# Gate weights fetched early into a shared buffer, and two more edge blocks moved beside the first attention

**Trace summary.** How to read it: one execution, slowest core, us unless ns; L and a number is a source line. 1 busy time by engine, 2 the same in 40 slices (tenths; PEclk the granted TensorE clock), 3 DMA queues, 4 the chain that set the end, 5 groups by cost and what they waited for, 6 DMA issues and landing times. The chain is left out here.

```text
span 4196.3 us, 74122 instructions
## 1 busy us (share of the span) xinstructions
PE 3931.6 (94%) x21542; PEld 3103.7 (74%) x21543; DVE 2689.6 (64%) x6459; ACT 1962.6 (47%) x3120; POOL 1636.5 (39%) x1585
## 2 busy tenths in 40 slices
PE   0699899999999999799999789999999999999999
PEld 0355576667777676587788668888888888888888
DVE  7555566666666666587788566566665656565655
ACT  5444323323222322232322266666666666666666
POOL 2466677777777777477777100000000000000000
PEclk9999999999999999899999889999999999999999
DMA  7666444444444443455555320000000000000000
GB/s 251 205 204 206 152 128 129 139 130 129 130 135 128 137 130 117 132 181 169 174 179 180 96 77 21 11 20 10 20 10 20 10 20 10 20 10 16 14 10 18
DMA packets 250551, 407.06 MB, mean 97 GB/s; under 512 B 43320, under 2 KB 185984, under 8 KB 250368
## 3 DMA queue, kind: packets, MB, share of 16 engines
q0 software_dynamic: 75072, 205.10, 16.7%
q1 hardware_dynamic: 172448, 195.76, 14.4%
q10 hardware_dynamic: 2848, 4.19, 0.3%
HBM read 326.01 MB, written 78.91 MB: 96 GB/s over the span
## 5 line engine op out<-in xcount | busy, mean ns | idle before, releaser
L637 POOL DMA_INDIRECT mix_msg<-xn_pairs,mix_edge_b x900 | 926.9, 1030 | 295.5 <-issue 275.6
L2209 DVE TENSOR_TENSOR moe_act_lo<-moe_act,moe_act_hi 128x512 fp32r<-128x512 f32 (+1 forms) x800 | 540.2, 683 | 511.2 <-ACT moe_act_hi L2077 508.8
L2077 ACT ACTIVATE moe_act<-moe_ps_h,moe_shift,moe_scale 128x512 f32<-128x512 f32 (+1 forms) x800 | 618.1, 773 | 392.8 <-PE moe_ps_h L1928 352.9
L2077 ACT ACTIVATE moe_act_hi<-moe_ps_h,moe_shift,moe_scale 128x512 fp32r<-128x512 f32 (+1 forms) x800 | 611.3, 764 | 0.0
L1352 POOL DMA_INDIRECT gru_msg<-xn_pairs,gru_edge x452 | 469.8, 1039 | 176.4 <-issue 147.4
L1928 PE MATMUL moe_ps_y<-moe_w_hi,moe_act_hi 128*128 128x256 f32 x1568 | 440.9, 281 | 6.0 <-DVE moe_x L2215 3.2
L1928 PE MATMUL moe_ps_y<-moe_w_lo,moe_act_hi 128*128 128x256 f32 x1568 | 438.0, 279 | 0.0
L1928 PE MATMUL moe_ps_y<-moe_w_hi,moe_act_lo 128*128 128x256 f32 x1568 | 437.5, 279 | 0.0
L2222 DVE SCALAR_TENSOR_TENSOR moe_x<-moe_ps_y,moe_gate,moe_x 128x256 f32<-128x256 f32 x784 | 325.5, 478 | 127.4 <-PE moe_ps_y L1928 127.4
L830 PE MATMUL mix_ps_pc<-mix_w,mix_h 128*128 128x256 f32 x1600 | 358.0, 379 | 0.5 <-issue 0.3
L673 PE MATMUL mix_ps_seg<-mix_msg,mix_hot 128*128 128x272 f16 x1308 | 311.5, 280 | 22.1 <-DVE mix_hot L1029 14.6
(11 more groups left out here) (248 smaller groups left out, 7690.0 us busy)
## 6 DMA issues: line engine op xcount, KB each, us to landing
mix_msg<-xn_pairs,mix_edge_b POOLq DMA_INDIRECT x900
xn_turned<-mix_xT SPq DMA_DIRECT2D x26, 512.0 KB, 3.7
mix_xT<-xn_turned SPq DMA_DIRECT2D x26, 512.0 KB
mix_xn<-xn_rows SPq DMA_DIRECT2D x25, 512.0 KB, 4.3
gru_xT<-xn_turned SPq DMA_DIRECT2D x25, 512.0 KB, 3.7
gru_raw<-in_x SPq DMA_DIRECT2D x25, 512.0 KB, 4.6
gru_raw<-mid_rows SPq DMA_DIRECT2D x25, 512.0 KB, 5.9
all_rows<-gru_raw SPq DMA_DIRECT2D x25, 512.0 KB, 3.3
```

The lines of the kernel that those rows point to most:

```text
L637: pool.indirect_dma_start(msg[c.place][:, k, 0:2 * D], None, d["pairs"], bass.IndirectOffsetOnAxis(edge[c.u][:, c.q, 0, k:k + 1], 0)).then ...
L2077: ins = act.activation(t[:, b, 0:tiles * P], p_h[l][b][:, 0:tiles * P], ACT.Relu, scale=scale[:, l, c:c + 1], bias=shift[:, l, c:c + 1])
L2209: dve.tensor_tensor(act_lo[l][e % 2][:, b, 0:tiles * P], act_f[l][:, b, 0:tiles * P], act_hi[l][e % 2][:, b, 0:tiles * P].bitcast(F32), AL ...
```

**Old kernel.**

| what | value |
|---|---|
| time, median of three | 4199.29 us |
| profiled execution: its time, its span | 4198.69 us, 4196.3 us |
| PE busy over the span | 3931.6 us (94%) |
| DVE, ACT, POOL busy | 2689.6, 1962.6, 1636.5 us |
| mean granted clock | 0.988 of full |
| 481 to 486 us: PE busy | 2.19 of 5.00 us |
| 486 to 491 us: PE busy, granted clock | 0.00 of 5.00 us, 0.51 |
| 491 to 500 us: PE busy, granted clock | 8.89 of 9.00 us, 0.70 |
| 1697 to 1725 us (between second pass and GRU): PE busy, granted clock | 3.60 of 28.00 us, 0.64 |
| 1725 to 1734 us: PE busy, granted clock | 6.16 of 9.00 us, 0.61 |
| 1760 to 2200 us (GRU slots with five blocks each): PE, DVE busy | 434.90, 349.56 of 440.00 us |
| 2300 to 2410 us: PE busy | 89.50 of 110.00 us |

**Computes.**

```python
xn = layernorm(x)
# graph branch: messages summed by destination, then a GRU cell
red = segment_sum(xn[src] + relvectors[rel], dst)
gi = red @ w_ih.T + b_ih
gh = xn  @ w_hh.T + b_hh
r, z = sigmoid(i_r + h_r), sigmoid(i_z + h_z)
g = (1 - z) * tanh(i_n + r * h_n) + z * xn
# linear attention and feed-forward, with two layer norms
q, k, v = xn @ Wq, xn @ Wk, xn @ Wv
att = phi(q) @ (phi(k).T @ v) / (phi(q) @ sum(phi(k)))
y = ln1(xn + att @ Wo + bo)
y = ln2(y + relu(y @ W1 + b1) @ W2 + b2)
x = x + g + y
x = x + mixture_of_8_experts(layernorm(x))
```

**Patch.** The two gate matrices no longer have a buffer of their own in the GRU stage: one shared buffer holds the query, output and first feed-forward matrices during the second pass, and then both gate matrices. They are loaded once the last group's matmuls on those three are done. The opening of the GRU stage is put in another order, with a semaphore of its own for the relation vectors. QP goes from 3 to 5, which leaves 111 blocks for the GRU stage.

```diff
-QA, QP, QB, QC = (2, 2), 3, (9, 9), (5, 5)
+QA, QP, QB, QC = (2, 2), 5, (9, 9), (5, 5)
...
+def shared_room(keep):
+    at = 0
+    for name, n in (("w1", FF), ("wq", D), ("wo", D)):
+        keep["mix_w"][name] = keep["room"][:, at:at + KT * n].rearrange("p (k n) -> p k n", k=KT)
+        at += KT * n
...
@@ second pass, SyncE
                 each_group(sp, group_b)
+                sp.wait_ge(q_mm, KT * GROUPS)
+                sp.wait_ge(wo_mm, GROUPS)
+                sp.wait_ge(ff1_mm, FT * GROUPS)
+                for s, weights in ((1, a["w_hhT"]), (0, a["w_ihT"])):
+                    sp.dma_start(keep["room"][:, s * KT * 3 * D:(s + 1) * KT * 3 * D].rearrange("p (k n) -> p k n", k=KT),
+                                 weights.rearrange("(k p) n -> p k n", p=P)).then_inc(keep["cell_w_in"][s], 16)
@@ lone attention, TensorE
                 project_out(0, after=True)
+                segment(IN_P.at(0, 0, 3), alone=True)
+                segment(IN_P.at(0, 0, 4), alone=True)
@@ lone attention, VectorE
                 attention(0)
-                edges_p(2)
+                for q in range(2, QP):
+                    edges_p(q)
                 attended(0)
@@ GRU stage, SyncE
                 edges(0, 0)
-                for s, weights in ((0, a["w_ihT"]), (1, a["w_hhT"])):
-                    sp.dma_start(raw[s], weights.rearrange(feats, p=P)).then_inc(w_in[s], 16)
                 sp.wait_ge(set_up, 2)
                 for band in range(0, STACK, BAND):
-                    sp.dma_start(rel[band:band + RELS, :], a["rel"]).then_inc(c_in, 16)
+                    sp.dma_start(rel[band:band + RELS, :], a["rel"]).then_inc(rel_in, 16)
@@ GRU stage, TensorE
-                pe.wait_ge(w_split, 2)
+                pe.wait_ge(w_split, 1)
                 def slot(g, u, i):
                     e = EARLY[u]
                     hidden_new(g, u, 0, after=not zeroth(g) and present(g - 1, QC[1 - u] - 1))
+                    if zeroth(g):
+                        pe.wait_ge(w_split, 2)
@@ GRU stage, ScalarE
                 take(0, 0)
-                act.wait_ge(c_in, 96)
+                high_weights(1)
+                act.wait_ge(xT_in[0], 16)
+                high_x(0, 0)
+                act.wait_ge(rel_in, 48)
                 act.activation(rel3[:, :], rel[:, :], ACT.Copy).then_inc(rel_split, 1)
                 turned_counts(0)
-                for s in range(2):
-                    act.wait_ge(w_in[s], 16)
-                    act.activation(w_hi[s][:, :, :], raw[s], ACT.Copy).then_inc(w_high, 1)
-                act.wait_ge(xT_in[0], 16)
-                high_x(0, 0)
+                high_weights(0)
                 high_r(0)
@@ GRU stage, VectorE
                 load_reach(0)
+                low_counts(0, 0)
+                low_weights(1, 0)
+                low_x(0, 0)
                 dve.wait_ge(rel_split, 1)
...
-                low_counts(0, 0)
-                dve.wait_ge(c_in, 96)
-                first_late()
+                dve.wait_ge(c_in, 48)
...
-                for s in range(2):
...
-                low_x(0, 0)
+                low_weights(0, 1)
+                first_late()
                 low_r(0)
```

More of the change, by code:

```diff
@@ L124 @@
 IN_A = Blocks(QA, GROUPS, 0)
-IN_P = Blocks((QP, 0), 1, PAIRS * SA + sum(QA) + QB[0], IN_A.used, 1)
-IN_B = Blocks(QB, GROUPS, sum(QA), IN_P.used, 1)
+IN_P = Blocks((QP, 0), 1, PAIRS * SA + sum(QA) + QB[0], IN_A.used, 2)
+IN_B = Blocks(QB, GROUPS, sum(QA), IN_P.used, 2)
 IN_C = Blocks(QC, GROUPS - 1, 0)
@@ L282 @@
 MIX_LOADS = 10
+ROOM = 2 * KT * 3 * D
 def mix_weights(nc, ctx, keep):
@@ L289, in mix_weights @@
     keep["mix_w"] = {n: m.sb(n, shape, F32) for n, shape in (
-        ("wkv", [P, KT, 2 * D]), ("wq", [P, KT, D]), ("wo", [P, KT, D]), ("w1", [P, KT, FF]),
-        ("w2", [P, FT, D]), ("bkv", [P, 2 * D]), ("row5", [P, 5, D]),
+        ("wkv", [P, KT, 2 * D]), ("w2", [P, FT, D]), ("bkv", [P, 2 * D]), ("row5", [P, 5, D]),
         ("col", [P, 3 * KT + FT]))}
+def shared_room(keep):
[3 more added lines that the diff above has]
+        at += KT * n
+    assert at == ROOM
 def load_mix_weights(eng, a, keep):
@@ L1217, in gru_phase @@
         m = Names(nc, ctx, "gru")
-        room = [m.sb(f"raw{s}", [P, KT * 3 * D], F32) for s in range(2)]
+        room = [keep["room"][:, s * KT * 3 * D:(s + 1) * KT * 3 * D] for s in range(2)]
         raw = [room[s][:, :].rearrange("p (k n) -> p k n", k=KT) for s in range(2)]
@@ L1248, in gru_phase @@
         seg = m.ps("seg", [P, 2, 2 * D])
-        w_in = [m.sem(f"w_in{s}") for s in range(2)]
-        c_in = m.sem("c_in")
+        w_in = keep["cell_w_in"]
+        rel_in, c_in = m.sem("rel_in"), m.sem("c_in")
         w_split, w_high = m.sem("w_split"), m.sem("w_high")
@@ L1512, in _, with high_weights @@
             def _(act):
+                def high_weights(s):
+                    act.wait_ge(w_in[s], 16)
+                    act.activation(w_hi[s][:, :, :], raw[s], ACT.Copy).then_inc(w_high, 1)
                 def take(n, g):
@@ L1706, in first_late, with low_weights @@
                                       ).then_inc(redo_steps, 1)
[L1708 to L1711, removed]
-                low_counts(0, 0)
-                dve.wait_ge(c_in, 96)
-                first_late()
-                dve.tensor_tensor(gate_b[:, :], gate_b[:, :], col[:, 0:2 * KT], ALU.add
-                                  ).then_inc(bias_sum, 1)
-                for s in range(2):
-                    dve.wait_ge(w_high, s + 1)
+                def low_weights(s, n):
+                    dve.wait_ge(w_high, n + 1)
                     dve.tensor_tensor(w_lo[s][:, :, :], raw[s], w_hi[s][:, :, :].bitcast(F32),
@@ L1770, in add_gru @@
                     dve.tensor_tensor(mid, p_out, mid, ALU.add).then_inc(sum_done, 1)
+                load_reach(0)
+                low_counts(0, 0)
+                low_weights(1, 0)
                 low_x(0, 0)
+                dve.wait_ge(rel_split, 1)
+                dve.tensor_tensor(rel3[2 * BAND:STACK, :], rel[2 * BAND:STACK, :],
+                                  rel3[2 * BAND:STACK, :].bitcast(F32), ALU.subtract).then_inc(rel_split, 1)
+                dve.wait_ge(c_in, 48)
+                dve.tensor_tensor(gate_b[:, :], gate_b[:, :], col[:, 0:2 * KT], ALU.add
+                                  ).then_inc(bias_sum, 1)
+                low_weights(0, 1)
+                first_late()
                 low_r(0)
@@ L2278, in build @@
             keep["red"] = s.sb("red", [P, TILES, RW], F32)
+            keep["room"] = s.sb("room", [P, ROOM], F32)
+            keep["cell_w_in"] = [s.sem(f"cell_w_in{k}") for k in range(2)]
             keep["iota"] = keep["red"][:, RT, 0:P]
@@ L2286, in build @@
                 mix_weights(nc, mix, keep)
+                shared_room(keep)
                 norm_phase(nc, a, d, keep)
```

**After the run.** The edit hardly moved the run time (+0.17%).

The changed kernel takes 4202.69 us (median of 12 runs, 4197.29 to 4208.58) beside 4194.43 us of the kernel before in the same comparison (12 runs, 4191.88 to 4200.48). The ratio is 1.0017, with a 95% interval of 1.001 to 1.0025: slower by some 7 us. The kernel before ran at medians from 4194 to 4205 us in the three comparisons of this study, so kernels are compared by their ratio to it.

What follows compares the result with a forecast made beforehand. The prediction took TensorE, 94% busy, to bound nearly the whole kernel. Its terms, -5.5 (GRU opening) + 2.5 (lone attention) - 3 (GRU slots), summed to -6 us, giving 4193 us, range 4186 to 4200.

Steps and rivals of the forecast that it cites:

- the opening of the GRU stage: From the wait before the first gate matmul: earlier matrices and a split fitted into the wait save 5.5 us.
- the delay of the attention that runs alone between the passes: Lone attention: VectorE's preparation of both new blocks makes the residual sum slip by 1 to 3 us, plus 2.5 us.
- the GRU stage's slots: GRU slots: two blocks less save TensorE 3.5 us at most, counted as minus 3 us for waits in the last slot.
- The collision of the early gate loads with the last gathers of the second pass: End of the second pass: 1.6 MB of gate matrices collide with the last gathers, and TensorE waits 4 us.
- the way to slower: Gate-load collision 4 us, attention delay 4 us or more, GRU opening gain only 2 us: 4202 us, under 0.2% over.

**Why the prediction was wrong.**

The prediction was 4193 us, 6 us faster, within 4186 to 4200 us, with chances of 27% for faster by over 0.2%, 70% for within 0.2% and 3% for slower by over 0.2%. The kernel became 0.17% slower, a ratio of 1.0017 (1.001 to 1.0025), and its 4202.69 us lie above the range. It stayed within 0.2%, but on the other side of zero and for a reason that the forecast did not hold, so that much is luck.

The main cause of the loss is a term that the prediction's sum did not have: GpSimd's time. The sum had three terms: the opening of the GRU stage, the delay of the attention that runs alone between the passes, and the GRU stage's slots. It priced a block moved beside this attention by TensorE's 1.2 us a visit (the matmuls of one block for one tile) and by VectorE's one-hot work. A block also takes four gathers of messages by GpSimd, each 0.95 us and 0.30 us of issue at best, 5 us in all. At the start of the second pass (attention and feed-forward, groups 0 to 24) GpSimd has little to spare: before the change, gathers and their issue filled 133.6 of 141.04 us in groups 0 to 2 and 530.3 of 531.94 us in groups 3 to 13. Its slack in groups 0 to 2 was the 7.79 us in which it stood still with a full ring of buffers. The prediction read the idle time of TensorE and VectorE at the attention and not that of GpSimd, which was using this very time to get ahead. With the two blocks gathered there, groups 0 to 2 of the second pass took 149.14 us instead of 141.04, with 6.9 us of waits for gathers where there had been none. These 8.1 us are more than the whole loss of some 7 us. With the two blocks moved and nothing else of the change, the kernel had a ratio of 1.0024 (1.0014 to 1.0033) and the same stretch took 149.03 us. With six of the eight new gathers left out, and the last of the five blocks now beside the attention put in the ring's oldest buffer, but all of the two blocks' matmuls and one-hot work kept, these groups took 141.13 us and the ratio was 0.9994 (0.9985 to 1.0003), against 1.0016 (1.0007 to 1.0025) for the changed kernel on the same chip, 0.0022 or 9 us. The buffer order alone brought them to 144.92 us: the change sends this last block to a buffer that comes free late, and GpSimd stood still for 6.96 us ahead of it.

Point by point:

- The opening of the stage of the GRU cell was forecast 5.5 us shorter, with a first gate matmul right behind the relations and group 0's features as the last arrival. That is what happened: the features' copy began as soon as they landed, and the stretch fell by 6.90 us. Right mechanism, a term 1.4 us too small. With the gate matrices alone, three blocks beside the attention as before, the ratio was 0.9984 (0.9975 to 0.9993): this part of the change is a gain, of some 7 us.
- The delay in the lone attention, plus 2.5 us, did not come. The forecast had VectorE prepare the second new block only after the first one's matmuls, behind the output projection. In the trace each new block has one visit, so the two hot buffers were enough: both matrices were ready at 480.7 us, and the residual sum at 482.39 waited for the projection alone. From the attention's first matmul to the second pass it took 19.2 us, against 19.3 before.
- The two blocks less in the slots of the GRU stage were forecast at minus 3 us, and "3.5 us at most". That bound does not follow from its own terms: two blocks of 1.3 to 2 visits at 1.2 us are 3.1 to 4.8 us. How many visits moved is seen in the profile: ahead of the GRU stage the blocks now take 1316 matmuls of 272 columns instead of 1308, four for each visit, so two visits or 2.4 us. From the first to the last gate matmul the slots took 675.3 us instead of 677.3, and all that follows the first gate matmul took 1.77 us less: right direction, two thirds of the size.
- The collision of the early gate loads with the last gathers of the second pass was named as a part of the way to slower, at 4 us, and stood at nothing in the sum. It is real, 2.3 us in one trace of the changed kernel and 4.8 us in another. With the early loads the last group took 51.00 us, and 50.68 with the gate part alone, 53.54 in a second trace of the changed kernel, 53.13 and 54.05 with the other buffer order; in the three kernels without them (the kernel before, with the two blocks alone, and with one block's sums repeated) it took 48.74, 48.14 and 47.05 us. So part of what the opening gains is lost just ahead of it. After the change, the loads' issue and the wait of the block behind them:

```profile
1693.60 0.44 SPq L638 DMA_DIRECT2D keep_room<-in_w_hhT  x1
1694.09 0.90 SPq L638 DMA_DIRECT2D keep_room<-in_w_ihT  x1
...
1699.46 0.29 PE L688 MATMUL mix_ps_seg<-mix_msg,mix_hot 128*128 128x272 f16 x1 [2.77 <-DMA mix_msg<-xn_pairs,mix_edge_b]
```

the kernel before at the same place, and the kernel with the two blocks alone, both of which load the gate matrices later:

```profile
1686.63 0.29 PE L673 MATMUL mix_ps_seg<-mix_msg,mix_hot 128*128 128x272 f16 x1 [1.84 <-DMA mix_msg<-xn_pairs,mix_edge_b]
```

```profile
1699.69 0.29 PE L673 MATMUL mix_ps_seg<-mix_msg,mix_hot 128*128 128x272 f16 x1 [0.86 <-DMA mix_msg<-xn_pairs,mix_edge_b]
```

The wait for gathers at this block is 2.77 us, against 1.84 and 0.86 without the loads; in the other traces with them it is 2.39 to 4.92 us. TensorE's own work in the last group also took longer, 45.15 us instead of 43.60, at a granted clock of 0.93 instead of 0.96. A gather that shares the DMA engines with the loads would explain the wait, but no run here looks at the engines one by one. The waits agree with the Trainium skill, "DMA: Bandwidth & Descriptors", section "Queues, rings and completion order": each DMA engine takes turns between the queues that have work for it.

What stays open: groups 3 to 13 took 4.95 us more than before. They took 531.9 and 532.2 us in the kernel before and with the gate matrices alone, and 536.8 to 538.6 us in the other six traces, also where only a block's sums were repeated (537.6) and where the lead at the pass's start was given back (538.6). So this part is not explained by the lead. It follows GpSimd's own time: in all eight traces the stretch is only 1.6 to 2.6 us longer than the gathers and 0.30 us of issue for each. The gathers were longer in it, 414.85 us for 398 instead of 410.90. The added time lies in those that overlap VectorE's 128x1024 sums of operands in SBUF, its query products or its one-hot operations: what these gathers took above 0.95 us each adds up to 34.7 us before and 38.3 after. The others, 207 before and 209 after, took 0.95 us on average in both. So it is how the gathers came to lie beside VectorE's work that changed. Why they did, no run here shows, and with one trace of each kernel (two of the changed one) it may be partly chance.

**What to carry to other kernels.**

Before filling an idle stretch of the busiest engine, list what every engine and queue does in it: here GpSimd used the stretch to fill a ring of buffers ahead of 14 groups in which gathers and their issue fill 664 of 673 us, and the idle time was already spent. Price a unit of work by every engine that has it to do, and above all by the one with the least slack in what follows (here four gathers per block, at 1.25 us each), not only by the engine that is busiest over the page. And when the number of blocks changes, check the order in which ring buffers come free: one block in the second oldest buffer instead of the oldest went with half of the loss in the first three groups (149.14 against 144.92 us). Last, add waits up by the place where they stand and not by the name of what came last: in two traces of the changed kernel the same wait, some 112 us into the second pass, is put down to a gather (2.02 us) and to a one-hot matrix (2.09 us).

**What the runs showed of the hardware.**

A gather's time on GpSimd depends on what VectorE does. Most take 0.95 us, but after the change:

```profile
492.42 1.22 DVE L1188 TENSOR_TENSOR mix_out<-mix_out,mix_row 128x1024 f32<-128x1024 f32 x1
492.49 1.99 POOL L652 DMA_INDIRECT mix_msg<-xn_pairs,mix_edge_b  x1 [0.30 <-issue]
```

The gather at 492.49 runs beside a 1.22 us sum of two operands in SBUF and takes 1.99 us. Between 500 and 1640 us of this trace, 153 gathers overlap such a 128x1024 sum and took 1.33 us on average; 55 overlap a sum of the same size with one operand in PSUM, and neither a one-hot operation nor a query product, and took 0.95 us. Before the change it was 156 at 1.29 us and 47 at 0.95 us. The Trainium skill, "GPSIMD Engine Reference", section "Specifications", says that GpSimd's SBUF interfaces are shared with VectorE, with contention when VectorE reads two SBUF inputs; the trace agrees. As GpSimd is full in groups 3 to 13, additions of this kind can cost time though VectorE itself is busy for only 332 of 532 us there.

The kernel that summed one block's messages three times took 21 us longer in the experts' stage, whose code had not changed: ten waits of TensorE of up to 2.0 us without a releaser, 16.9 us in all. This is unexplained.
